# Weights' high and low parts interleaved element by element, and h and the FFN's inner product moved by 256 bytes

**Profiler page.** The page is one execution under the profiler, slowest core; times in us unless marked ns, Lnnn a source line. Parts: engine busy times, 40 slices in busy tenths (PEclk is TensorE's granted clock), DMA queues, the critical chain, the costliest instruction groups (busy, mean ns, idle before and its releaser), DMA issues.

```text
span 717.7 us, 9923 instructions
## 1 busy us (share of the span) xinstructions
PE 709.0 (99%) x3182; PEld 588.4 (82%) x3182; DVE 530.3 (74%) x893; ACT 241.2 (34%) x404; POOL 24.2 (3%) x38
## 2 busy tenths in 40 slices
PE   8999999999999999999999999999999999999996
PEld 8788888888888888888888888888888888888875
DVE  6898677776768768686786777767687686867655
ACT  3542323423233242333323234232333423333331
POOL 4000000000000000000000000000000000000000
PEclk9999999999999999999999999999999999999998
DMA  8925406253251633416254162532516334161503
GB/s 258 183 89 111 123 22 139 76 119 116 50 126 58 133 101 84 106 44 149 85 113 121 23 141 70 121 113 54 122 58 135 99 88 108 39 148 25 117 1 61
DMA packets 117247, 70.49 MB, mean 98 GB/s; under 512 B 11504, under 2 KB 108272, under 8 KB 117232
## 3 DMA queue, kind: packets, MB, share of 16 engines
q1 hardware_dynamic: 114544, 68.59, 39.3%
q10 hardware_dynamic: 2528, 1.70, 0.8%
q0 software_dynamic: 160, 0.01, 0.0%
HBM read 37.77 MB, written 16.78 MB: 76 GB/s over the span
## 4 chain that ended last, share of the span: by engine, by line
PE 95%; DVE 1%; ACT 0%; issue 0%; DVEq 0%
PE pj L784 95%; DVE stats L464 0%; DVE h L593 0%; DVE yT L661 0%; DVE y L664 0%; DVE y L632 0%; DVE gate L620 0%; DVE gate L626 0%; ACT gate L434 0%; DVE gate L659 0%; DVE y L638 0%; DVE y L652 0%; DVE yT L650 0%; DVE wz_lo L525 0%; DVE mean_rstd L474 0%
## 5 line engine op out<-in xcount | busy, mean ns | idle before, releaser
L580 DVE SCALAR_TENSOR_TENSOR zh<-pj,bias,z 128x512 f32<-128x512 f32 x64 | 48.0, 750 | 105.0 <-PE pj L784 95.6
L400 ACT ACTIVATE z<-pj,bias 128x512 f32<-128x512 f32 x64 | 44.0, 688 | 236.3 <-PE pj L784 236.3
L784 PE MATMUL pj<-xT_hi,wz_hi 128*128 128x512 f32 (+1 forms) x260 | 100.6, 387 | 0.3 <-DVE wz_lo L525 0.3
L784 PE MATMUL pj<-xT_lo,wz_hi 128*128 128x512 f32 (+1 forms) x260 | 100.3, 386 | 0.0
L784 PE MATMUL pj<-xT_hi,wz_lo 128*128 128x512 f32 (+1 forms) x260 | 100.3, 386 | 0.0
L784 PE MATMUL pj<-xT_hi,wh_hi 128*128 128x512 f32 (+1 forms) x260 | 100.3, 386 | 0.0
L784 PE MATMUL pj<-xT_hi,wh_lo 128*128 128x512 f32 (+1 forms) x260 | 100.3, 386 | 0.0
L784 PE MATMUL pj<-xT_lo,wh_hi 128*128 128x512 f32 (+1 forms) x260 | 100.3, 386 | 0.0
L784 PE MATMUL pj<-h_hi,wg_hi 128*128 128x512 f32 (+1 forms) x256 | 99.3, 388 | 0.0
L784 PE MATMUL pj<-h_hi,wg_lo 128*128 128x512 f32 (+1 forms) x256 | 99.2, 387 | 0.0
L784 PE MATMUL pj<-h_lo,wg_hi 128*128 128x512 f32 (+1 forms) x256 | 99.2, 387 | 0.0
(11 more groups left out here) (94 smaller groups left out, 1121.1 us busy)
## 6 DMA issues: line engine op xcount, KB each, us to landing
x_q<-in_L_attn_x_dram SPq DMA_DIRECT2D x64, 256.0 KB, 5.1
x_tok<-in_L_attn_x_dram SPq DMA_DIRECT2D x15, 1024.0 KB, 5.0
xn_q<-x_tok SPq DMA_DIRECT2D x240, 64.0 KB, 2.1
out_dram<-y SPq DMA_DIRECT2D x60, 256.0 KB, 4.3
gate<-in_L_attn_W_g_dram SPq DMA_DIRECT2D x4, 256.0 KB, 8.2
out_dram<-y SPq DMA_DIRECT2D x4, 192.0 KB, 3.7
x_tok<-in_L_attn_x_dram SPq DMA_DIRECT2D x2, 256.0 KB, 4.2
x_tok<-in_L_attn_x_dram ACTq DMA_DIRECT2D x2, 256.0 KB, 4.5
```

Source lines behind the costliest of these rows:

```text
L400: act.activation(z[:, c % 2, :], u[:, :], ACT.Sigmoid, bias=bias[:, c:c + 1]).then_inc(z_a_ready, 1)
L580: dve.scalar_tensor_tensor(zh[:, c % 2, :], pj_bank(Z_H + 2 * c + 1)[:, :], bias[:, K + c:K + c + 1], z[:, c % 2, :], ALU.add, ALU.mult).t ...
L784: mm = pe.matmul(dst, st, mv, start=(i == 0 and j == 0), stop=end)
```

**Starting point.**

- median of 3 runs: 719.57 us (719.18 to 719.71)
- profiled execution: 719.47 us, span 717.7 us
- TensorE matmul busy: 709.0 us (99%), 3,182 matmuls
- weight loads busy: 588.4 us (82%)
- VectorE / ScalarE / GpSimd busy: 530.3 / 241.2 / 24.2 us
- granted TensorE clock, mean: 0.997 of full speed

**Reference program.**

```python
xn = layernorm(x)
z  = sigmoid(xn @ W_z + b_z)            # fast and slow halves, 512 columns together
ht = xn @ W_h + b_h
h  = scan(h = (1 - z) * h_before + z * ht)   # along the tokens
gate = sigmoid(h @ W_g + b_g)
ffn  = square(relu(xn @ Ws1)) @ Ws2     # 512 -> 256 -> 512
out  = x + gate * h + ffn + routed      # routed: experts whose weight is truncated to 0 unless it is exactly 1
```

**Patch.** The pair of buffers of each weight becomes one buffer with a last axis of 2: element 0 is the high part, element 1 the low one. Consecutive columns of a weight chunk are then 8 bytes apart instead of 4, for the writes that split the weights and for the weight loads. A filler of 256 bytes ahead of `h_hi` moves `h_hi`, `h_lo`, `hidT_hi`, `hidT_lo` and all buffers behind them by 256 bytes; `xT_hi` and `xT_lo` stay. The instructions are the same ones in the same order.

```diff
         row_start = sb("row_start", [P, (2048 - 128) // 4])
-        wz_hi, wz_lo = sb("wz_hi", [P, K, D], F32R), sb("wz_lo", [P, K, D], F32R)
-        wh_hi, wh_lo = sb("wh_hi", [P, K, D], F32R), sb("wh_lo", [P, K, D], F32R)
-        wg_hi, wg_lo = sb("wg_hi", [P, K, D], F32R), sb("wg_lo", [P, K, D], F32R)
-
-        w1_hi, w1_lo = sb("w1_hi", [P, K, F], F32R), sb("w1_lo", [P, K, F], F32R)
-        w2_hi, w2_lo = sb("w2_hi", [P, KF, D], F32R), sb("w2_lo", [P, KF, D], F32R)
+        def hi_lo(name, chunks, columns):
+
+            both = sb(name, [P, chunks, columns, 2], F32R)
+            return both[:, :, :, 0], both[:, :, :, 1]
+
+        wz_hi, wz_lo = hi_lo("wz_hi_lo", K, D)
+        wh_hi, wh_lo = hi_lo("wh_hi_lo", K, D)
+        wg_hi, wg_lo = hi_lo("wg_hi_lo", K, D)
+        w1_hi, w1_lo = hi_lo("w1_hi_lo", K, F)
+        w2_hi, w2_lo = hi_lo("w2_hi_lo", KF, D)
         xT_hi, xT_lo = sb("xT_hi", [P, K, TOK], F32R), sb("xT_lo", [P, K, TOK], F32R)
+        step_h = sb("step_h", [P, 256 // 4])
         h_hi, h_lo = sb("h_hi", [P, K, TOK], F32R), sb("h_lo", [P, K, TOK], F32R)
         hidT_hi, hidT_lo = sb("hidT_hi", [P, KF, TOK], F32R), sb("hidT_lo", [P, KF, TOK], F32R)
```

**After the run.** Slower: a run takes 3.0% more time than it did.

The kernel takes 739.21 us after the change (median of 4 runs) and 719.38 us before it: 1.0296 times as long, with a 95% interval of 1.0272 to 1.032. The profiled execution's span grew from 717.7 to 737.4 us, at the same mean granted clock of 0.997. One of the four runs, at 745.64 us, lifts the ratio; the medians alone give 739.21 / 719.38 = 1.0276.

What follows compares the result with a forecast made beforehand. TensorE was taken to bound the kernel throughout, with 3,072 matmuls x 226.7 ns = 696 us, 41 us of it fixed. Load and stream keeping their pace gave sum 0, so 719.5 us, range 700 to 738.

Steps and rivals of the forecast that it cites:

- fixed part: In TensorE's 512-column matmuls: 13.3 ns each whatever the length, 41 us of 696 us; only this can answer to the change.
- sum 0: Likeliest case for TensorE's matmuls: load and stream keep their pace, no net change, 719.5 us.
- The slack argument: At TensorE's weight loads: 188 ns each, starting beside the matmul ahead, so 38 ns are free before setting the pace.
- The rival for slower: At the weight loads: sparser load needs twice the fixed part, 26.6 ns per matmul, adding 41 us; slower's chance 0.31.
- The rival for faster: In the matmuls: load and stream collide over the same memory, new addresses ease it; 706 or 678.6 us; chance about 0.3.
- The split of the weights: Strided writes of the split weights, once in the first tile: a few tenths of a us at most.

**Why the prediction was wrong.**

**The cause.** Reading the weights with a step of 8 bytes instead of 4 slows each 512-column matmul from 226.7 to 233.3 ns, and the 3,036 of them in the trace make 20.2 us, the measured loss being 19.8. With the interleaving alone the kernel took 739.4 us, with the shift alone 719.4, with high and low parts in one buffer but consecutive columns 719.5, and with only the z and h weights at 8 bytes, high and low parts apart, 729.3. The step of the loads is thereby shown as the cause; a common buffer, high beside low part in the same 16 bytes, and the shift are ruled out. By what mechanism the step acts is not shown.

**What bounds the kernel.** The prediction said that TensorE's matmuls bound it from start to end, at 226.7 ns each, of which 13.3 ns do not depend on the length (the rest is the column time, 106.7 ns for each 256 columns), and that only this fixed part could answer to the change. The place was right: the chain is 95% matmuls before and after, and the mean granted clock is 0.997 in both. (It counted 3,072 matmuls of 512 columns where the trace has 3,036, which changes its sums by under 1 us.)

**The step that failed.** It said that load and stream keep their pace in the likeliest case, "sum 0", since 38 ns of the 188-ns load were free before it set the pace. That term measured 6.65 ns per matmul: the fixed part grew from 13.3 to 20.0 ns. The slack argument was the fault. The load stayed inside its slack, 193 to 196 ns long under matmuls 233.3 ns apart, and they came later all the same. A load that ends in time was taken to be a load that costs nothing. The trace before spoke against reading a limit off the recorded length: in its first tile loads of 0.19 us start every 0.12 us, under 256-column matmuls 120.0 ns apart.

```profile
13.86 0.19 PEld L784 LDWEIGHTS pj<-xT_hi,wz_hi 128*128 128x128 f32 x1
13.98 0.19 PEld L784 LDWEIGHTS pj<-xT_hi,wz_lo 128*128 128x128 f32 x1
```

So 188 ns was no least distance between loads, and 38 ns was no measure of what they had to spare. With the z products cut into shorter streams at the doubled step, the 128-column matmuls and their loads came 117.8 ns apart, and the recorded loads there were 196 ns long.

**The rival for slower** let the fixed part double, for 760 us, and priced a quarter of that at 730. Of this rival the direction and the place came true, and the size lay between its two figures: the fixed part grew by half of 13.3 ns. The range ended at 738, 1.2 us short.

**The rival for faster,** a collision of load and stream over addresses that the shift would ease, has no support: with the shift alone (719.4 us), and with it added to the interleaving (739.2 against 739.4 us), the mean pace stayed where it was. Whether the 13.3 ns are such a collision, which other addresses might ease, was not tried.

**The split of the weights** was given a few tenths of a us at most. That held for the kernel's time: VectorE's busy time grew by 0.1 and ScalarE's by 0.6 us (its writes of the high parts of z took 669 ns each against 620), but the first 512-column matmul began earlier, at 18.41 us against 18.66.

**What a page's rule would have given.** The Trainium skill, page "SBUF — State Buffer", section "Door 1: The DMA port swizzle", says that SBUF has lines of 16 bytes and that two accesses to each line are enough for the full rate. By that rule a step of 8 bytes is free and the time stays at 719.5 us. The traces agree for streams of 256 columns (120.0 ns before and after) and, in the run that cut the z products into shorter streams, of 384 columns (173.3 ns, the column time plus the same 13.3 ns). They disagree for 512, where the step costs 6.65 ns; the measurement decides. The same section gives "4 fp32", 16 bytes, as the step that is still free, though such a load makes one access to each line. With the z and h weights at that step it was not free: 256-column matmuls went from 120.0 to 233.3 ns.

**What stays open.** Why the 6.65 ns come at 512 columns and not at 384 or 256 is not shown. Too little time for the load does not explain it, since at the same step streams of 256 and 384 columns leave it less and do not pay. Whether load and stream meet inside the engine or in the memory was not tried.

**What to carry to other kernels.**

Keep the columns of stationary weights consecutive in SBUF where TensorE is the bound: put parts that belong together side by side as whole rows of a chunk, which costs nothing here (719.5 us), and not element by element (739.2 us). A weight load that ends before the next matmul starts may still cost time, so take the cost from the distance between the matmuls' starts, and do not conclude from the slack behind a load's recorded length that a different load is free. Try the layout on one product before all of them: the cost showed up in proportion, 9.7 us for half of the matmuls.

**What the runs showed of the hardware that was not expected.**

- At a step of 8 bytes the distance between matmuls depends on the stream's length in a way that no constant per load gives: column time plus 13.3 ns at 256 and 384 columns, plus 20.0 ns at 512.
- Where loads set the pace, it about doubled with the step: 117.8 ns per load of 128 columns at 8 bytes (measured on 128-column matmuls), 233.3 ns at 16 bytes (on 256-column matmuls). The recorded lengths of these loads, 0.20 and 0.33 us, are longer than the distance between them. For consecutive columns no run shows this limit; it lies at or under 120 ns, since 256-column matmuls came at that distance.
- The same mean pace of 233.3 ns came once as an alternation of 229 and 238 ns (the whole change) and once evenly (without the shift), also in products whose operands lie at the same addresses in both. That is one trace of each, so what the alternation depends on is open.
